# Four record chunks in front of the loop over node blocks, and counts on 16-bit block numbers, in a graph layer with routed experts

## The diff under test

The records of four chunks are packed and stored before the loop over blocks, in all engine programs that take part; so the loops go with blocks 8 lower for the same chunk, and the last 25 blocks rather than the last 17 have no chunk beside them. The square root for the norms and the first two copies of transposed rows on ScalarE stand behind these four packs. Seventeen counts rather than five stand ahead of the statistics, so the last 13 or so passes of the block loop have none. The counts no longer read the 32-bit destinations against 128, 256, ...: two added instructions shift the destinations right by 7 and copy the result to bfloat16, and the counts compare these block numbers with 1, 2, ... and write their unused output as bfloat16.

```diff
-EARLY = 5
+EARLY = 17
+PRE = 4
...
-        junk = sb(start_ctx, "junk", [P, COLS])
+        blk_id = sb(start_ctx, "blk_id", [P, COLS], I32)
+        blk_row = sb(start_ctx, "blk_row", [P, COLS], BF16)
+        junk = sb(start_ctx, "junk", [P, COLS], BF16)
...
-                    pool.iota(thr[:, :], pattern=[[P, BLOCKS]], base=P, channel_multiplier=0,
+                    pool.iota(thr[:, :], pattern=[[1, BLOCKS]], base=1, channel_multiplier=0,
...
                     for u in range(2):
                         load_chunk(u, u)
-                    with sp.Fori(0, CHUNKS // 2 - 1) as j:
+                    for c in range(PRE):
+                        store_chunk(c, c % 2)
+                        load_chunk(c + 2, c % 2)
+                    with sp.Fori(PRE // 2, CHUNKS // 2 - 1) as j:
                         for c in range(2):
                             for u in range(2):
-                                store_rows(j * 4 + (2 * c + u), u)
+                                store_rows(j * 4 + (2 * c + u - 2 * PRE), u)
                             store_chunk(j * 2 + c, c)
                             load_chunk(j * 2 + (2 + c), c)
                     for c in range(CHUNKS - 2, CHUNKS):
                         for u in range(2):
-                            store_rows(2 * c + u, u)
+                            store_rows(2 * (c - PRE) + u, u)
                         store_chunk(c, c % 2)
-                    with sp.Fori(2 * CHUNKS, BLOCKS - 1, 2) as b:
+                    with sp.Fori(2 * (CHUNKS - PRE), BLOCKS - 1, 2) as b:
...
-                    act.wait_ge(var_ok, 1)
-                    act.activation(rstd[:, :], mv[:, :, 1], ACT.Sqrt, bias=eps[:, 0:1]).then_inc(std_ok, 1)
...
-                        if not isinstance(j, int):
+                        if not (isinstance(j, int) and j == 0):
                             act.wait_ge(rec_out[u], j * 32)
...
                     act.wait_ge(pen_ok, 1)
+                    for c in range(PRE):
+                        pack(c // 2, c % 2)
+                    act.wait_ge(var_ok, 1)
+                    act.activation(rstd[:, :], mv[:, :, 1], ACT.Sqrt, bias=eps[:, 0:1]).then_inc(std_ok, 1)
                     copy_xt(0, 0)
                     copy_xt(1, 1)
-                    for c in range(2):
-                        pack(0, c)
-                        for u in range(2):
-                            next_xt(2 * c + 2 + u, u)
-                    with act.Fori(1, CHUNKS // 2) as j:
+                    with act.Fori(PRE // 2, CHUNKS // 2) as j:
                         for c in range(2):
                             pack(j, c)
                             for u in range(2):
-                                next_xt(j * 4 + (2 * c + 2 + u), u)
-                    with act.Fori(2 * CHUNKS + 2, BLOCKS - 1, 2) as b:
+                                next_xt(j * 4 + (2 * c + 2 + u - 2 * PRE), u)
+                    with act.Fori(2 * (CHUNKS - PRE) + 2, BLOCKS - 1, 2) as b:
...
+                    dve_steps(dve.tensor_scalar(blk_id[:, :], dst_sb[:, 1:COLS + 1], P.bit_length() - 1, None, ALU.arith_shift_right))
+                    dve_steps(dve.tensor_copy(blk_row[:, :], blk_id[:, :]))
                     def count(b):
-                        dve.tensor_scalar(junk[:, :], dst_sb[:, 1:COLS + 1], thr[:, ds(b, 1)], 0.0, ALU.is_lt, ALU.add,
+                        dve.tensor_scalar(junk[:, :], blk_row[:, :], thr[:, ds(b, 1)], 0.0, ALU.is_lt, ALU.add,
                                           accum_out=cnt[:, ds(b + 1, 1)]).then_inc(cnt_ok, 1)
...
-                    with dve.Fori(2, BLOCKS - 3, 2) as b:
+                    def pair(b, counts):
                         for u in range(2):
                             dve.wait_ge(xt_ps, b + (u + 1))
                             norm(b + (2 + u), u)
-
-                            dve.wait_ge(cnt_ok, b + (u + EARLY - 2))
-                            count(b + (u - 2))
+                            if counts:
+                                dve.wait_ge(cnt_ok, b + (u + EARLY - 2))
+                                count(b + (u - 2))
 
                             dve.wait_ge(f_out[u], b * 8)
                             rows_out(b + u, u)
+                    with dve.Fori(2, BLOCKS - EARLY + 2, 2) as b:
+                        pair(b, True)
+                    with dve.Fori(BLOCKS - EARLY + 2, BLOCKS - 3, 2) as b:
+                        pair(b, False)
```

## The computation

```python
# x (6250, 256); src, dst (200000,), edges sorted by dst; edge_attr_16 (200000, 16), edge_attr_4 (200000, 4)
def gnn(feat, e_pro, mask, W_n, attn_l, attn_r, attn_m, src, dst):
    feat_src = (feat @ W_n).reshape(N, 8, 32)
    el = einsum('nhd,hdt->nht', feat_src, attn_l)          # (N, 8, 4)
    er = einsum('nhd,hdt->nht', feat_src, attn_r)
    em = einsum('ef,hft->eht', e_pro, attn_m)
    e = leaky_relu((sum_t el[src]*mask + sum_t er[dst]*mask + sum_t em*mask) / 3.0)
    a = segment_softmax(e, dst)                            # over the edges of one dst
    return segment_sum(feat_src[src] * a, dst)
x = x + gnn(layernorm(x), edge_attr_16, edge_attr_4, ...)
x = x + ffn(layernorm(x))     # 8 experts, the best 2 for each node, silu(h1) * h3, hidden 682
```

## Baseline

| what | value |
|---|---|
| time, median of 3 runs | 4448.66 us (4435.57 to 4450.24) |
| the profiled execution's own time | 4443.4 us |
| its span | 4441.7 us |
| PE busy in the span | 3165.9 us (71%) |
| DVE busy | 1993.1 us (45%) |
| POOL busy | 1846.0 us (42%) |
| ACT busy | 1600.8 us (36%) |
| DMA, mean over the span | 120 GB/s |
| the 49 counts (line 407) | 91.8 us busy, 1,873 ns each |
| first row block's statistics begin (line 415) | 38.41 us |
| barrier behind the table build | about 231 us |

### One profiled run, no edit

One profiled execution on the slowest core, in us unless ns is written; L12 is line 12 of the kernel. 1 busy time (PEld: TensorE's weight loads), 2 busy tenths in 40 slices (PEclk: granted clock), 3 DMA queues, 4 the chain that ended last, 5 costly groups with the idle time before them and its releaser, 6 DMA issues. The chain is left out here.

```text
span 4441.7 us, 67202 instructions
## 1 busy us (share of the span) xinstructions
PE 3165.9 (71%) x12540; PEld 2419.7 (54%) x12541; DVE 1993.1 (45%) x4936; ACT 1600.8 (36%) x3638; POOL 1846.0 (42%) x2017
## 2 busy tenths in 40 slices
PE   3551587777777777777777777777504999999950
PEld 1331466666656566566666566665503777777730
DVE  5711355555555555555555555556531111111123
ACT  2321345444445454544445444544201222222210
POOL 0014356555556555555556565562053000000035
PEclk8765667767777766777667776677557999999975
DMA  7774344454444544444444444455343100001025
GB/s 224 229 263 143 108 130 134 130 142 131 131 130 134 140 135 133 130 131 131 140 132 132 132 134 139 135 124 64 112 171 114 32 31 31 31 31 32 31 76 169
DMA packets 337210, 535.22 MB, mean 120 GB/s; under 512 B 167849, under 2 KB 255967, under 8 KB 327370
## 3 DMA queue, kind: packets, MB, share of 16 engines
q0 software_dynamic: 97776, 309.23, 25.9%
q1 hardware_dynamic: 214238, 202.11, 14.8%
q10 hardware_dynamic: 25036, 22.45, 1.5%
HBM read 432.74 MB, written 100.82 MB: 120 GB/s over the span
## 5 line engine op out<-in xcount | busy, mean ns | idle before, releaser
L857 POOL DMA_INDIRECT rows<-table,idx x1664 | 1574.3, 946 | 1127.0 <-issue 489.7
L900 PE MATMUL ps_acc<-rows,hot 128*128 128x264 f32 x3328 | 1329.4, 539 | 327.4 <-DVE acc L1195 255.3
L900 PEld LDWEIGHTS ps_acc<-rows,hot 128*128 128x128 f32 x3328 | 800.5, 266 | 473.2 <-issue 351.7
L1195 DVE TENSOR_TENSOR acc<-acc,ps_acc 128x264 f32 x832 | 357.2, 429 | 1022.9 <-remote 415.5
L885 PEld LDWEIGHTS ps_term<-er,hot_t 128*128 128x128 f32 x3328 | 652.6, 259 | 287.7 <-issue 231.3
L885 PE MATMUL ps_term<-er,hot_t 128*128 x3328 | 627.3, 321 | 135.0 <-issue 99.2
L1181 DVE TENSOR_TENSOR rows<-rows,ps_p 128x512 f32<-128x512 f32 x832 | 566.2, 681 | 2.4 <-ACT ps_p L1003 0.5
L992 ACT ACTIVATE hot<-iota_row,neg_rel 128x128 f32<-128x128 f32 x1664 | 546.2, 388 | 9.8 <-PE ps_acc L900 6.1
L1656 PE MATMUL ps_h<-w,acc 128*128 x1680 | 528.7, 457 | 0.6 <-issue 0.6
L1579 POOL DMA_DIRECT2D slots_y<-acc x105 | 56.7, 540 | 851.4 <-ACT acc L1596 851.4
L967 ACT COPY e_t<-ps_e 128x128 f32<-128x128 f32 x208 | 57.4, 276 | 962.8 <-issue 377.3
(11 more groups left out here) (249 smaller groups left out, 2978.0 us busy)
## 6 DMA issues: line engine op xcount, KB each, us to landing
dst_row<-rel_d SPq DMA_DIRECT2D x52, 1024.0 KB
rows<-table,idx POOLq DMA_INDIRECT x1664
rec<-rec_d SPq DMA_DIRECT2D x848, 24.0 KB
rec_d<-acc SPq DMA_DIRECT2D x16, 1050.0 KB
slots_x<-zero_row ACTq DMA_DIRECT2D x24, 640.0 KB
acc<-slots_x SPq DMA_DIRECT2D x105, 128.0 KB
slots_y<-acc POOLq DMA_DIRECT2D x105, 128.0 KB, 2.0
acc<-in_edge_attr_dram SPq DMA_DIRECT2D x16, 700.0 KB
```

The lines of the kernel that those rows point to most:

```text
L857: pool.indirect_dma_start(rows[w][:, t, :], None, table, bass.IndirectOffsetOnAxis(ap=idx[w][:, t:t + 1], axis=0)).then_inc(gathered[w * Q ...
L900: last = pe.matmul(ps_acc[m % 2][:, 0:PW], hot[m // QI % 2][:, m % QI * G + j, :], rows[m // NI][:, tile_of(m % NI, j), 0:PW], start=(j == ...
L1195: dve.tensor_tensor(so_far, so_far, ps_acc[m % 2][:, 0:PW].rearrange("p (h d) -> p h d", h=HEADS), ALU.add).then_inc(added, 1)
```

## Timing with the edit

Change in run time: +0.19%.

The changed kernel takes 4455.18 us (median, 4443.09 to 4464.85); the kernel before, timed beside it, takes 4446.81 us (4435.57 to 4456.4). The ratio is 1.0019, 95% interval 1.0013 to 1.0025: slower by 8 us, interval 6 to 11 us. The profiled execution took 4446.62 us, with a span of 4445.0 us.

The account below looks back on a forecast made before the run. Transfers bind the table build to 183 us, then VectorE; 74 + 92 + 56 = 222 us instead of 231 gives 4440 us, or 4424 with faster counts and 4461 in the slow case; predicted 4438 us, range 4418 to 4453.

Parts of the forecast that it names:

- Transfers standing still from 45 to 60 us, to be filled by four chunks in front: Table build, 45 to 60 us: transfers 2% busy; four chunks go out from there on, leaving the loop 12.
- the end of the chunks at 166 us: Table build: 12 chunks left to the loop at 7.7 us each, 92 us, counted from 74 us.
- No gain from 16 bits: VectorE's counts: about one column a cycle, nothing expected from 16 bits; two to four times as fast given one in four.
- Late start of the loop, near 72 instead of 57 us: Before the block loop: seventeen counts take 33 us, new instructions about 3; statistics begin 14.5 us late.
- VectorE sets the pace behind the last chunk, so a pass without its count of 1.88 us takes 1.9 instead of 2.8 us: Table build's tail, 25 blocks: about 9 with counts at 2.8 us, 16 without at 1.9: 25 + 31 = 56 us.
- my sum: Table build: 74 + 92 + 56 = 222 us for the stage that ended at 231, 9 us less.
- The rival, TensorE at its lower level in the tail, 3.1 us a pass: Tail: late start stays, TensorE slows; stage ends at 243 us, kernel 4461 us; chance of slower by over 0.3%: 0.08.
- Nothing moves behind the build: Stages after the table build: no change stated; the 9 us saved in the build was carried straight to 4440 us.

## Review

### Why the prediction was wrong

I expected 9 us less and it became 8 us more, 2 us above the upper end of my range. The main cause: what was taken off VectorE did not stand on the path. The count of 1.88 us in each pass ran beside TensorE's transposes and projection, so a pass behind the last chunk took 2.75 us with it and 2.75 us without, and the early start of the chunks was used up by eight more passes behind them and a loop that starts 14 us late. With everything behind the table build left out, the changed kernel took 258.05 us against 254.31: the build is 3.7 us longer, where I expected it 9 shorter.

- **Transfers standing still from 45 to 60 us, to be filled by four chunks in front.** Right. They are busy 77% there now, and the last pack started 15.0 us earlier in the kernels cut behind the build. I had put the end of the chunks at 166 us; the last pack ended at 162 us in the whole kernel and at 164 in the one that ends behind the build.
- **No gain from 16 bits.** Right. With this part alone the kernel took 4446.6 us, ratio 1.0001 (0.9991 to 1.001), and each count 1.874 us. The Trainium skill (VectorE: DVE Perf Modes, "The perf-mode tier table") gives `tensor_scalar` on bf16 in SBUF its fourfold mode. The trace does not show it for the form with an accumulated result: 1,600 columns took 1.87 us in bf16. The plain shift of 1,600 int32 columns took 0.98 us, about two columns in the time of one. That is the rate of the twofold mode, which the table gives for `tensor_scalar` on fp32 in SBUF.
- **Late start of the loop, near 72 instead of 57 us.** Right: the first normalise came at 70.6. What I didn't see is that the packs alone cause it too: with the four packs in front and the counts as before, VectorE waited 13.07 us for the square root, which ScalarE reaches only behind the fourth pack.
- **VectorE sets the pace behind the last chunk, so a pass without its count of 1.88 us takes 1.9 instead of 2.8 us.** This step failed. VectorE was busy 37.5 of 42 us, and I took a busy engine for the one that sets the pace. The pass is a ring of VectorE, TensorE and VectorE again, about 0.4 + 1.5 + 0.8 us and the hand-overs, 2.75 in the mean. The count filled the 1.7 us in which VectorE would have waited for TensorE. With the counts moved ahead alone the passes without them were still 2.75 us apart, with VectorE idle in two thirds of the time, and the kernel took 4465.52 us, ratio 1.0042 (1.0029 to 1.0055). That the order of the two programs closes the ring is read from the kernel; no run changed it. In my sum the 25 passes behind the last chunk stood at 56 us; at 2.75 us each they are 69, and 222 us becomes 235 us, which is 4 later than 231, not 9 earlier. That the measured 3.7 us lies so near is in part luck, since the chunks ended 2 to 4 us before my 166. Two slips in the sum change little: it starts the loop's chunks at 74 us, where I had the loop start near 72, and it counts 16 passes without a count, where the kernel has 15.
- **The rival, TensorE at its lower level in the tail, 3.1 us a pass.** Not what happened: the granted clock behind the last chunk was 1.00 in the changed kernel. Its other half, that the late start stays, did happen. Where the clock was 0.50, with only the four packs in front, the passes were 3.9 to 4.2 us apart, so a whole tail at that level would have cost far more than the 3.1 us that I put down.
- **Nothing moves behind the build.** I didn't say it, but the sum assumed it. The build accounts for 3.7 of the 8.4 us, and 4.5 with the item list and the weights. Some 4 us more seem to lie in or behind the edge loop, whose code the change leaves alone; with 5 or 6 executions of each cut kernel this rest is uncertain by about as much. That an edit which leaves the work and its order alone can cost this much is shown: the kernel before with 49 memsets of an unused tile in VectorE's idle time took 4456.69 us against 4443.86, ratio 1.0026 (1.0015 to 1.0036), and in its trace the build ended as before. But not every edit does it: the two added instructions and the tiles of the 16-bit counts alone changed nothing (1.0001). Whether such an effect makes up the rest in the changed kernel is not shown, and how it works is open.

### What to carry to other kernels

Before work is moved off an engine that is busy 90% of a stretch, follow one pass through all engines: if its waits close a ring, whatever stands in the shadow of another engine's turn is free, and moving it ahead gains nothing and can make the start late. When an instruction is moved behind others in an engine's program (here a square root behind four packs), ask who waits for it. And differences of a few tenths of a per cent in a long kernel are better placed with several executions of both versions cut short behind the stage in question than with two traces.

### What the runs showed of the hardware that was not expected

- Adding 49 small VectorE memsets (1.4 us, in idle time) and a tile of 196 bytes a partition to the first stage made the kernel 0.26% slower (0.15 to 0.36), and in its trace that stage ended as before. Adding two instructions of 1 us and two tiles of 9.6 KB a partition in all, with a third tile 3.2 KB smaller, made no measured difference (ratio 1.0001).
- The edge loop of one and the same kernel took 2590.6 us in one trace and 2599.0 in another, with the granted clock at 0.71 and 0.70.
- VectorE's count with an accumulated result runs at the same 1.87 us for int32 in and f32 out as for bf16 in and out.
